# A graph network kernel: 21 instead of 23 of the 50 tiles weighed ahead of the attention's way back

### What does this kernel compute?

```python
def get_H(xx):
    z = xx @ W_fc.T
    e = jax.nn.sigmoid(jnp.concatenate([z[src], z[dst]], axis=-1) @ W_attn.T)
    emax = jax.ops.segment_max(e, dst, num_segments=n)
    w = jnp.exp(e - emax[dst])
    denom = jax.ops.segment_sum(w, dst, num_segments=n)
    h = jax.ops.segment_sum(w / denom[dst] * z[src], dst, num_segments=n)
    ...
    return jnp.sum(E_new)
dHdx = jax.grad(get_H)(x)
```

### What was edited?

The list of tiles that are weighed ahead has 21 entries, spread evenly over the 50, in place of 23. Every other count follows from `len(BEFORE)`.

```diff
         HOT = dram("hot", (P, NR))
-        BEFORE = [t for t in range(NT) if t * 23 % NT < 23]
+        BEFORE = [t for t in range(NT) if t * 21 % NT < 21]
         WEIGHED = dram("weighed_cells", (4 * len(BEFORE) * P, HALF))
```

### Where does the old version spend its time?

How to read it: one execution, slowest core, us unless ns; L and a number is a source line. 1 busy time by engine, 2 the same in 40 slices (tenths; PEclk the granted TensorE clock), 3 DMA queues, 4 the chain that set the end, 5 groups by cost and what they waited for, 6 DMA issues and landing times.

```text
span 8956.1 us, 77283 instructions
## 1 busy us (share of the span) xinstructions
PE 4824.6 (54%) x27580; PEld 2533.1 (28%) x27580; DVE 4430.1 (49%) x6256; ACT 2686.8 (30%) x2176; POOL 5315.5 (59%) x5420
## 2 busy tenths in 40 slices
PE   1000005999556777776557765635554002719976
PEld 0000005888412222222222222224443001403333
DVE  6789855777300000000089892048887563057760
ACT  0111110000000000000089891046665772047740
POOL 5777777777777777777771004777777775720000
PEclk6555555555577999997789996567776555959986
DMA  9886216444299999999899999845554995959867
GB/s 232 309 296 245 56 45 125 148 153 151 87 414 406 414 407 415 410 415 410 355 244 282 266 283 244 314 161 190 192 184 169 369 364 201 376 155 362 321 262 284
DMA packets 1032387, 2399.37 MB, mean 268 GB/s; under 512 B 567336, under 2 KB 593066, under 8 KB 1010586
## 3 DMA queue, kind: packets, MB, share of 16 engines
q1 hardware_dynamic: 829562, 2154.96, 66.7%
q0 software_dynamic: 183808, 141.33, 6.4%
q10 hardware_dynamic: 18720, 99.26, 2.9%
HBM read 1616.83 MB, written 696.35 MB: 258 GB/s over the span
## 4 chain that ended last, share of the span: by engine, by line
DMA 32%; POOL 24%; PE 17%; DVE 9%; issue 9%; ACT 4%; DVEq 3%; ACTq 2%; SPq 1%; POOLq 0%
DMA arena<-cells_w 15%; POOL arena L497 11%; POOL cells_w L500 9%; DMA arena<-cells_c 9%; PE ps L756 5%; PE ps L1131 5%; DMA weighed_cells<-arena 5%; POOL xd L500 3%; PE ps L2572 2%; ACT arena L1108 2%; ACTq L1107 2%; DVE ps L2052 1%; PE ps L2565 1%; DMA arena<-hot 1%; ACT arena L1106 1%
## 5 line engine op out<-in xcount | busy, mean ns | idle before, releaser
L756 PE MATMUL ps<-arena 128*64 128x458 f32 (+2 forms) x7252 | 1337.9, 649 | 632.3 <-DMA arena<-cells_w 629.2
L497 POOL DMA_INDIRECT arena<-t_a,arena x832 | 789.1, 948 | 970.5 <-DMA t_a<-arena 717.3
L1131 PE MATMUL ps<-arena 128*33 128x400 f32 x6336 | 1148.0, 517 | 363.4 <-DVE arena L1126 284.9
L500 POOL DMA_INDIRECT sorted<-arena x832 | 885.5, 1064 | 293.6 <-issue 293.6
L500 POOL DMA_INDIRECT cells_c<-arena x832 | 814.0, 978 | 295.8 <-issue 295.8
L497 POOL DMA_INDIRECT arena<-t_kv,idx x832 | 826.5, 993 | 258.6 <-issue 253.3
L500 POOL DMA_INDIRECT cells_w<-arena x832 | 815.4, 980 | 276.2 <-issue 276.2
L500 POOL DMA_INDIRECT xd<-arena x832 | 817.2, 982 | 255.5 <-issue 253.4
L783 DVE COPY carry<-ps 64x128 f32<-64x128 f32 (+1 forms) x5 | 1.5, 296 | 1825.6 <-PE ps L756 1825.6
L756 PEld LDWEIGHTS ps<-arena 128*64 128x64 f32 (+1 forms) x7252 | 431.8, 146 | 1518.4 <-issue 858.5
L1131 PEld LDWEIGHTS ps<-arena 128*33 128x33 f32 x6336 | 364.4, 114 | 1144.6 <-issue 653.1
(11 more groups left out here) (552 smaller groups left out, 9415.7 us busy)
## 6 DMA issues: line engine op xcount, KB each, us to landing
arena<-cells_w SPq DMA_DIRECT2D x245, 3200.0 KB
arena<-cells_c SPq DMA_DIRECT2D x294, 800.0 KB, 6.9
arena<-cells_turned SPq DMA_DIRECT2D x200, 800.0 KB, 7.4
cells_w<-arena SPq DMA_DIRECT2D x49, 3200.0 KB, 22.3
weighed_cells<-arena SPq DMA_DIRECT2D x92, 1600.0 KB, 14.0
arena<-weighed_cells SPq DMA_DIRECT2D x92, 1600.0 KB, 9.6
cells_c<-arena SPq DMA_DIRECT2D x50, 1600.0 KB, 5.8
cells_turned<-arena SPq DMA_DIRECT2D x100, 800.0 KB, 5.3
```

The costliest lines, as they stand in the source:

```text
L497: return pool.indirect_dma_start(dst, None, table, bass.IndirectOffsetOnAxis(ap=index, axis=0))
L500: return pool.indirect_dma_start(table, bass.IndirectOffsetOnAxis(ap=index, axis=0), source, None)
L756: mm = pe.matmul(bank[base + k][g * f:(g + 1) * f, 0:m], rows_of, tile[:, g * width + at:g * width + at + m], start=first, stop=last, skip ...
L1131: last = pe.matmul(bank[4 * h + c][64 * kind:64 * kind + 33, 0:400], own[:, t, :], moving[:, 400 * c:400 * c + 400], start=t == 0, stop=do ...
```

### What were the times without the change?

| | |
|---|---|
| median of 3 runs | 8950.91 us |
| the profiled execution, its time | 8957.86 us |
| its span in the trace | 8956.1 us |
| TensorE busy | 4824.6 us (54%) |
| VectorE busy | 4430.1 us (49%) |
| ScalarE busy | 2686.8 us (30%) |
| GpSimd busy | 5315.5 us (59%) |
| stores of weighed cells | 92 of 1600 KB |
| reads of weighed cells | 92 of 1600 KB |
| cells moved by DMA, all queues | 2399.37 MB |

### What happened to the run time?

About level: a run takes 0.41% less time than it did.

The kernel after takes 8916.33 us (median of 6 runs, 8906.2 to 8922.83), the kernel before beside it 8951.51 us (8950.21 to 8956.41). The ratio is 0.9959, with a 95% interval of 0.9946 to 0.9972: 35 us less, and between 25 and 48 by the interval. The profiled execution has a span of 8914.1 us against 8956.1 us, 42 us less; it is one run of each, the one before at 8957.86 us lying above all six runs beside the change, so it is used for where time went, not for how much.

A forecast was written before the change was run, and what follows sets the result against it. The prediction took the transfer-bound weighing ahead, through GpSimd's wait at the run ends, and TensorE in the way back as the bounds. From 8950.9 us it took 47 and added 4: 8908 us, 8 in 10 between 8898 and 8922.

The forecast's parts named there:

- 8 pieces fewer at 5.91 us each, so 47 us: Weighing ahead: 2 tiles x 2 phases x 2 halves fewer, 47.3 us, nearly all counting; floor 45 us.
- GpSimd's wait is what is paid: GpSimd's reading of the run ends: its 47.22 us wait for the last piece is on the path, no other engine hiding it.
- A third tile would bring nothing: Weighing ahead: two tiles' 47.3 us is just GpSimd's wait, so a third tile would have given nothing.
- The way back keeps TensorE's pace: Way back: ScalarE 478 and VectorE about 495 us stay under TensorE's 586; 8 more made pairs under 1 us each, 4 us added.
- The strongest case against the change: Way back: TensorE at ScalarE's pace pays 34 us plus some 3 per new pair, 58 against 47, 8962 us; slower overall: 0.02.
- The sum: Whole kernel: 8950.9 - 47 + 4 = 8908 us, 8 in 10 between 8898 and 8922.

### Why was the prediction right, and where it was off?

**The main cause.** The change makes the stage shorter in which weights for the attention's way back are made ahead (the weighing ahead), and both chains that lead on, GpSimd's scatters and the sums on TensorE and VectorE, start from the run ends that can be joined only when it is over. The joined ends were put at 7424.3 us instead of 7463.9, 39.6 us earlier. With only the weighing ahead cut to 21 tiles, and the way back left at 23, the kernel took 8907.8 us against 8948.9, 41 us less. Against it stand some 5 us that the way back grew by (592.3 to 597.3 us), as ScalarE and VectorE make two more tiles in it. The change as a whole took 8916.3 us against 8951.5, 35 us less.

**8 pieces fewer at 5.91 us each, so 47 us: the mechanism held, the size was off by 7 us.** A piece is half of a tile in one phase, and two tiles less are 8 of them. In the traces the joined ends moved by 39.6 us, and with the weighing ahead alone cut GpSimd still waited 9.6 us of its 47. The step took the mean interval of all the pieces and left out that what runs beside the last ones would change too. In the kernel before, GpSimd came to its wait at 7416.7 us, and the last pieces were made while it sent nothing. When GpSimd was kept scattering there (its reading of the ends put two steps later, 23 tiles as before), first start to joined ends took 553.4 us (6907.4 to 7460.8), against 549.8 and 548.2 us in the two traces in which it was idle for 46 to 47 us. The products of that weighing ahead:

```profile
L1200 DVE TENSOR_TENSOR arena<-ps,arena x92: 1815/1824/1826, 6907.4 to 7446.4; 128x1600 f32<-128x1600 f32 x92
```

From the last of them to the joined ends it is 11.8 and 12.3 us in the two traces with the idle end, and 14.3 to 15.2 in the three in which GpSimd scatters on. So some 4 of the 7 us are the quiet end, which the change took away: after it, GpSimd scatters until 11.6 us before the joined ends. With a further two tiles taken out, where GpSimd scatters to the end of either, the last product moved by what the step would have it, and a little more:

```profile
L1200 DVE TENSOR_TENSOR arena<-ps,arena x76: 1811/1824/1825, 6912.2 to 7357.6; 128x1600 f32<-128x1600 f32 x76
```

That is 445.4 us from first to last start, where the two traces with 84 pieces have 495.1 and 492.8: 47.4 to 49.7 us for 8 pieces. The other 3 us lie within what single traces differ by, and are left open.

**GpSimd's wait is what is paid: right for this change, wrong as the reason.** The prediction said that the wait stood on the path because no other engine's work followed it. In the kernel with 23 tiles and the wait filled with scatters, all but 13 us of it, the time was 8944.0 against 8948.9 us (ratio 0.9997, 0.9988 to 1.0007). GpSimd was 45 us earlier through its scatters, and the next pass still had to wait for VectorE, which had the sums of the gradient at 7820 us. The change gained because it moved the start of both chains. That this step did no harm to the forecast is luck: the 8 pieces and the wait came to the same 47 us, so the sum by pieces looked like a sum by the wait.

**A third tile would bring nothing: wrong.** Two tiles did not use up the wait; 10.6 us of it were left. With 19 tiles weighed ahead the kernel took 8899.9 us (5 runs, all below the six with 21, though the intervals of the ratios, 0.9933 to 0.996 and 0.9946 to 0.9972, overlap), and its trace is 16 us shorter than that of the kernel with 21: the ends are put 10.6 us earlier, and GpSimd waited 1.5 us instead of 7.8 for the landing of its small put (an indirect store of these ends), when the large loads that follow the weighing ahead had been issued 49 to 52 us before it instead of 8 to 10. The loads as the reason are an inference from the order of the two. That a third tile alone gains was not run.

**The way back keeps TensorE's pace, and pays 4 us for pairs of tiles made on the spot one after the other, under 1 us for each of 8 new pairs: right in size by the traces, not in the reason given.** ScalarE's busy time in the window of 613 us over the way back came out at 476 us (478 forecast), VectorE's at 492 (495 forecast). The stage took 592.3, 589.7 and 593.1 us in three traces with 23 tiles, and 597.3 and 595.5 us with 21, so 4.7 us more. The kernel in which only the way back was changed took 8953.0 us against 8948.9 (between 5 us less and 11 more, so the times alone don't show it). That each pair of made tiles costs its own bit does not follow, though: with 19 tiles there are 12 pairs a phase instead of 8 (and 4 with 23), and the stage took 595.6 us. What the 5 us are made of stays open.

**The strongest case against the change** was TensorE falling in with ScalarE for 34 us and more. It did not come, not even with 19 tiles, where ScalarE is busy 508 us of 613 and TensorE 583.

**The sum** of 8908 us missed the measured 8916 by 8 us, inside its range: 7 for the size of the first term, the rest is below what the traces can divide.

### What carries over to other kernels?

A wait of one engine shows how much a join comes too late, not what an earlier join is worth: look for every chain that starts from the join, and see at which of them the next stage ends its wait. Where work ahead of time is limited by transfers, ask whether the pieces at its end run in quieter surroundings than the rest, and whether the change takes that quiet end away. A balance between work made ahead and work made on the spot is worth stepping through beyond the point where the first wait seems used up: here 19 tiles were at least as good as 21.

### What did the runs show of the hardware that was not expected?

A GpSimd put (an indirect store) of a few small rows made GpSimd wait 7.8 us when large loads had been issued 8 to 10 us before it (7.4 to 9.1 us over five traces, 5 to 11 us before it), and 1.5 us in the one trace where they had been issued 49 to 52 us before. The spread of the runs was larger than the smaller effects looked for: 21 runs of the unchanged kernel on one chip lay between 8933.03 and 8957.97 us, which is why differences of 5 us are read here from stages of traces and not from medians.
